# Latent attention: the values products of key chunks 0 and 1, and of 3 and 4, issued in pairs

## The diff under test

The values product of chunk 3 moves from the first slot to the second, right ahead of that of chunk 4, and that of chunk 0 from the third slot to the fourth, right ahead of that of chunk 1. Nothing else changes; the products, their order among themselves and all waits stay.

```diff
@@ -2123,8 +2123,6 @@
                         maxima(nxt, 0)
                     if new is not None:
                         project_q(new)
-                    if old is not None:
-                        values(old, 3)
 
                     if nxt is not None:
                         maxima(nxt, 1)
@@ -2138,6 +2136,7 @@
                         squares_q(new)
                         project_ka(new)
                     if old is not None:
+                        values(old, 3)
                         values(old, 4)
                         sums(old, new)
 
@@ -2152,8 +2151,6 @@
                     if new is not None:
                         squares_ka(new, old)
                         project_kb(new)
-                    if now is not None:
-                        values(now, 0)
 
                     if nxt is not None:
                         maxima(nxt, 5)
@@ -2167,6 +2164,7 @@
                         squares_kb(new)
                         project_v(new)
                     if now is not None:
+                        values(now, 0)
                         values(now, 1)
```

## The program it belongs to

```python
# x = ctx_1024 (4, 77, 128), latents = layernorm(x) (4, 512, 128), 16 heads of 64
xn = layernorm(x, ln_x_g, ln_x_b)
ln = layernorm(latents, ln_l_g, ln_l_b)
q = (ln @ Wq).reshape(b, m, h, d).transpose(0, 2, 1, 3)
kv = jnp.concatenate([xn @ Wkv, ln @ Wkv], axis=1)      # 77 + 512 = 589 keys
kv = kv.reshape(b, n + m, 2, h, d)
k = kv[:, :, 0].transpose(0, 2, 1, 3)
v = kv[:, :, 1].transpose(0, 2, 1, 3)
qn = rmsnorm(q, qn_g) * scale
kn = rmsnorm(k, kn_g)
sim = jnp.einsum('bhid,bhjd->bhij', qn, kn)
attn = jax.nn.softmax(sim.astype(jnp.float32), axis=-1)
out = jnp.einsum('bhij,bhjd->bhid', attn, v)
out = out.transpose(0, 2, 1, 3).reshape(b, m, h * d)
return out @ Wout + bout
```

## Where the time went without the edit

| | before |
|---|---|
| time, median of 3 runs | 1609.73 us (1602.86 to 1611.27) |
| the profiled execution: its own time, and its span | 1608.09 us, 1606.3 us |
| mean granted TensorE clock | 0.913 |
| TensorE busy, whole span | 1349.8 us (84%) |
| VectorE, ScalarE, GpSimd busy, whole span | 803.4, 738.7, 510.7 us |
| values products (L2042), 640 matmuls | 172.4 us busy, mean 617 ns |
| reductions of the maxima (L2271), 256 | 197.0 us busy, mean 770 ns |

### One profiled run, no edit

The page is one execution under the profiler, slowest core; times in us unless marked ns, Lnnn a source line. Parts: engine busy times, 40 slices in busy tenths (PEclk is TensorE's granted clock), DMA queues, the critical chain, the costliest instruction groups (busy, mean ns, idle before and its releaser), DMA issues. The chain is left out here.

```text
span 1606.3 us, 19887 instructions
## 1 busy us (share of the span) xinstructions
PE 1349.8 (84%) x6747; PEld 585.0 (36%) x6747; DVE 803.4 (50%) x1568; ACT 738.7 (46%) x1442; POOL 510.7 (32%) x465
## 2 busy tenths in 40 slices
PE   5878688658946999999999999999856894787998
PEld 2223322324523333333333333433234562222443
DVE  4856687342334555545554555555252222741555
ACT  4455435343424566556565566566332343344221
POOL 0100360025510355445454455355405651100000
PEclk9989899569976899999999999999968996899899
DMA  8400400628531000000000000000031113001460
GB/s 258 167 14 1 121 1 1 231 84 296 195 94 60 0 1 1 1 1 1 1 1 0 1 1 0 1 1 1 0 140 37 44 41 93 3 1 52 107 139 20
DMA packets 46848, 88.79 MB, mean 55 GB/s; under 512 B 7639, under 2 KB 27991, under 8 KB 45847
## 3 DMA queue, kind: packets, MB, share of 16 engines
q1 hardware_dynamic: 42206, 78.20, 15.6%
q0 software_dynamic: 4544, 9.32, 2.1%
HBM read 79.56 MB, written 11.08 MB: 56 GB/s over the span
## 5 line engine op out<-in xcount | busy, mean ns | idle before, releaser
L2271 DVE TENSOR_REDUCE a_nmp<-a_SP 128x2 bf16<-128x590 f32 (+1 forms) x256 | 197.0, 770 | 267.5 <-PE a_SP L2024 265.6
L2199 ACT ACTIVATE a_prob<-a_TP 128x512 f32<-128x512 f32 x256 | 138.9, 594 | 156.4 <-PE a_TP L2012 155.4
L2042 PE MATMUL a_O<-a_prob,a_V 128*64 128x512 f32 (+1 forms) x640 | 172.4, 617 | 0.6 <-DVE a_on L2309 0.6
L2009 PE MATMUL a_TP<-a_qn,a_kn 64*128 64x512 f32 (+1 forms) x640 | 166.3, 597 | 0.5 <-DVE a_negm L2334 0.5
L2356 POOL TENSOR_TENSOR a_acc<-a_acc,a_prob 128x512 f32<-128x512 f32 x128 | 158.5, 1270 | 3.2 <-DVE a_acc L2322 1.6
L2346 POOL TENSOR_TENSOR a_acc<-a_prob 128x512 f32<-128x512 f32 x64 | 79.8, 1266 | 206.8 <-ACT a_prob L2199 206.8
L672 DVE TENSOR_REDUCE a_nm<-a_SP 128x6 bf16<-128x462 f32 x144 | 78.3, 579 | 40.5 <-PE a_SP L372 24.4
L2024 PEld LDWEIGHTS a_SP<-a_knb,a_qnb 64*128 64x128 bf16 x512 | 24.8, 93 | 163.3 <-issue 86.7
L834 POOL TENSOR_TENSOR a_biasQk<-a_biasQ,a_negQ 128x1232 bf16<-128x1232 f32 x12 | 32.3, 2710 | 148.8 <-DVE a_negQ L730 130.1
L2024 PE MATMUL a_SP<-a_knb,a_qnb 64*128 64x295 bf16 (+1 forms) x512 | 76.5, 295 | 3.2 <-DVE a_nmp L2271 2.6
L2454 POOL DMA_INDIRECT f_xs<-token_rows,f_slot_in x32 | 30.9, 966 | 109.1 <-DVE f_slot_in L2533 95.5
(11 more groups left out here) (426 smaller groups left out, 2767.4 us busy)
## 6 DMA issues: line engine op xcount, KB each, us to landing
ring_w<-in_F_w SPq DMA_DIRECT2D x64, 512.0 KB
f_wb<-routing_weights SPq DMA_DIRECT2D x6, 1024.0 KB, 9.9
f_yg<-dispatched SPq DMA_DIRECT2D x20, 256.0 KB, 4.2
a_maskT<-in_maskT SPq DMA_DIRECT2D x4, 576.0 KB
a_biasT<-in_biasT SPq DMA_DIRECT2D x1, 2304.0 KB
f_b<-in_F_b SPq DMA_DIRECT2D x1, 1664.0 KB
f_W<-in_F_w SPq DMA_DIRECT2D x1, 1536.0 KB
f_W<-in_F_w SPq DMA_DIRECT2D x1, 1408.0 KB
```

Source lines behind the costliest of these rows:

```text
L2009: nc.tensor.matmul(TP[0:hi - lo, h, :], kn[HALF[h], g % 4, lo:hi], qn[HALF[h], g % 4, :], start=True, stop=False)
L2042: mm = nc.tensor.matmul(O[HALF[h], :], V[0:n, g % 4, kc, HALF[h]], prob[0:n, kc, h, :], start=kc == 0, stop=kc == NC - 1)
L2199: nc.scalar.activation(prob[0:n, kc, h, :], TP[0:n, h, :], ACT.Exp, bias=rowneg[0:n, g // NP:g // NP + 1] if kc == 0 else 0.0)\
L2271: nc.vector.tensor_reduce(nmp[:, u // 2, u % 2, :], SP[:, :, 0:hi - lo], AX.X, ALU.max, negate=True).then_inc(s_used, 1)
```

## Forecast, written ahead of the run

The prediction took TensorE to set the pace; 0.35 us of waits less 0.20 us of saved switches gave +0.15 us a round, about +5 us over 32 rounds, hence 1613 us, range 1604 to 1623 us.

## On the chip

The kernel needs nearly the same time, 0.46% more.

| | before | after |
|---|---|---|
| time, median, measured side by side | 1608.55 us (1602.86 to 1615.8) | 1615.73 us (1609.81 to 1627.11) |
| ratio | | 1.0046, 95% interval 1.0034 to 1.0059 |
| span of the profiled execution | 1606.3 us | 1613.5 us |
| mean granted TensorE clock | 0.913 | 0.914 |
| one steady round of the attention | 18.89 us | 19.05 us |

The kernel became slower by about 7 us. The round is the distance between two runs of the instruction that combines a pair's maxima on VectorE (L2327 before, L2325 after); 26 of the 31 distances are steady rounds, and they agree within 0.02 us. (Three of the others are 7.1 us longer in both kernels, where a batch ends, and the first and the last are shorter.) From the first to the last of these marks the attention took 600.32 us before and 605.64 us after, 5.3 us more.

The account below looks back on a forecast made before the run.

Parts of the forecast that it names:

- TensorE sets the pace of the stage: In the stretch shown, TensorE was busy 149.80 of 150.00 us at granted clock 1.00; a round takes about 18.8 us.
- Maxima 5 would wait 0.2 to 0.3 us for the reduction: Third slot: without the values product, maxima 5 wait about 0.2 to 0.3 us for the DVE reduction freeing their bank.
- The exponentials of chunk 0 would hold scores 1 by 0.1 us: First slot: exponentials end at 984.22, scores 1 would be ready 0.14 us behind 984.04, so wait about 0.1 us.
- Each new pair saves 0.10 us: Values products put beside their neighbours: each pair saves a switch, 1.01 against 0.91 us, so 0.20 us a round.
- The sum: Per round, 0.35 us lost less 0.20 gained, +0.15 us; over 32 rounds about +5 us, 0.3%.
- The whole kernel: About +5 us, predicted 1613 us; chance of faster by over 0.5% 0.10, within 0.5% 0.65, slower by over 0.5% 0.25.
- The strongest way to the other side: Switches give nothing back and both waits stand in full: 32 times 0.4 us is 13 us, about 1622 us.

## Afterwards

### Why the prediction was right

The kernel became slower by 7.2 us, forecast was about 5 us. The main cause of the measured outcome: the values product of chunk 0, about 1.01 us of TensorE work, had stood ahead of maxima 5 (the sixth piece of the row maxima, `maxima(nxt, 5)`), behind the projections of keys and context values, and covered the time in which VectorE normalizes the output and then reduces maxima 4. Maxima 5 need the PSUM bank that this reduction frees. With the product gone from there, TensorE waits 0.27 us for that reduction in every round, at a granted clock of 1.00, in a stage where it had no gap. Where the reduction was put ahead of the normalization and nothing else was altered, the round fell from 19.05 to 18.79 us and the kernel from 1.0046 to 0.9977 of the time before.

Point by point:

- **TensorE sets the pace of the stage.** Right. It was busy 149.80 of 150.00 us before and 148.46 after, and every tenth that a round of TensorE gained or lost came out in the kernel's time, up to about 2 us: with rounds of 18.74, 18.79, 18.94, 19.01, 19.05 and 19.15 us (18.89 before) the kernels took 0.9972, 0.9977, 1.0015, 1.0022, 1.0046 and 1.0064 of the time before, in the same order.
- **Maxima 5 would wait 0.2 to 0.3 us for the reduction.** Right, 0.27 us. It could be read before: the reduction ended 0.21 us behind the point at which the values product started, and 0.05 us more pass between its end and the start of maxima 5 (991.59 and 991.64).
- **The exponentials of chunk 0 would hold scores 1 by 0.1 us.** Right as far as it went, 0.09 us. The prediction's own rows give 0.04 us (the exponentials end at 984.22, scores 1 would be ready at 984.18); rounding this up to 0.1 was not reasoned, and it fits because TensorE starts 0.06 us behind the end of the exponentials. But the step was not complete: after this wait the fp32 matmuls of scores 1 took 0.96 us to their bf16 part instead of 0.86, another 0.10 us. With the product of chunk 3 moved alone this ate the gain: 0.19 us lost, 0.15 won, and the round rose from 18.89 to 18.94 us.
- **Each new pair saves 0.10 us.** Too small. The product taken out freed 1.01 us and the one added beside its neighbour took 0.86, so a pair saves 0.15 us. The 0.10 came from comparing a product ahead of bf16 work with one ahead of fp32 sums; two products next to each other are closer still. With the product of chunk 0 moved alone and its wait removed by the early reduction, the round was 0.15 us shorter than before and the kernel took 0.9972 of the time.
- **The sum.** +0.15 us was predicted from 0.35 lost less 0.20 gained; +0.16 was measured from 0.46 lost (0.27, 0.09 and 0.10) less 0.30 gained. Both sides were 0.1 us too small, and the errors cancelled: that the sum is so close is luck, though the wait that decides it was foreseen.
- **The whole kernel.** +5 us was predicted (the forecast of 1613 us fits this added to the 1608.09 us of the profiled execution; added to the median of 1609.73 us it would be 1614.5). From the marks of the rounds the attention took 5.3 us longer, in one execution of each kernel, and the median rose by 7.2 us (the interval of the ratio gives 5.5 to 9.5 us). The 2 us between are not explained. A small part may be the clock: among the runs on record of one and the same kernel, a mean granted clock lower by 0.001 goes with about 1 us more, and the runs of the changed kernel had 0.9116 in the mean, those of the kernel before, in the experiments, 0.9125. This is an estimate; whether the change lowers the clock elsewhere was not tested. The ratio of 1.0046 lies within the 0.5% that the forecast gave the best chance, but its interval reaches to 1.0059.
- **The strongest way to the other side,** no switch gain and about 1622 us, did not come true: the switches gave more, not less. (Its 0.4 us a round is more than the two waits of 0.35 us that it names; these would give 11 us and about 1621.)

The Trainium skill says in Perfetto Trace Analysis, in Optimization Strategy under Identifying Performance Opportunities, that one should find the gaps of the most contended engine, see which semaphore and which instruction end them, and make that dependency start sooner; and that a gap which repeats for a stretch can mean that there isn't enough room for buffers in SBUF or PSUM. The trace agrees with the first: TensorE waited for the reduction 30 times between 560 and 1140 us (0.20 us idle in the round shown, 0.27 us from start to start), the line named the reduction, and an earlier start of that reduction removed the gap from the steady rounds. The second fits the program, in which the maxima have one buffer, but a second one was not tried, so no run here shows it.

### What to carry to other kernels

On a saturated in-order engine, an independent piece of work between a producer's trigger and the consumer's need is cover. Before moving it, take the releaser's end in the trace and subtract the start of the piece to be moved; what is positive is the new wait, once per round, here with some 0.05 us more between the releaser's end and the start behind it (0.21 us read before, 0.27 measured). Grouping like work does save the switch (0.15 us a pair here), so the question is which spot still has cover to spare, and whether the other engine can do the wanted result first, as it could here once nothing else needed the later one. And judge such a change by the length of the repeated round: one profile of each kernel had placed the whole difference in another stage.

### What the runs showed that was not expected

- A wait of TensorE cost more than its own length in one place: 0.09 us of wait ahead of scores 1 was followed by a scores group 0.10 us longer (0.96 instead of 0.86 us from its start to its bf16 part). The same group behind maxima that did not have to wait took 0.86 us (scores 2, from 988.67 to 989.53). Ahead of maxima 5, which are bf16, the wait of 0.27 us came alone, and the scores group behind them kept its 0.86 us. The traces show one difference: the first weights of the scores were loaded 0.14 us ahead of their first matmul before (985.05 and 985.19), and 0.01 us ahead behind the wait (982.85 and 982.86), while behind maxima 5 they were again 0.13 us ahead (991.65 and 991.78). That the late weights make the group longer fits this, but was not tested.
- The granted clock rose to full at different times in the two profiles (0.84 against 0.98 in the stretch 520 to 560 us) though the mean over the whole span was the same (0.913 and 0.914). In the stage behind the attention, whose program is the same in both kernels, the two profiles differ by 7.2 us (441.5 and 448.7 us from the table load at 1164.8 us to the end), and the granted clock was lower there in the profile after: 0.81, 0.83 and 0.92 from 1164.8 to 1300, to 1450 and to 1606 us, against 0.84, 0.85 and 0.94 before. A difference of this size between two single profiles does not show where the change acts.
- Two instructions off TensorE's path became longer with nothing changed in them: VectorE's addition of chunk 0's exponentials took 1.86 us instead of 1.28, and one cast on GpSimd 1.13 us instead of 0.68. Before, they overlapped by 0.14 us (995.99 to 997.27 and 995.45 to 996.13), after, the cast lies wholly within the addition (993.88 to 995.74 and 994.07 to 995.20). The cause was not tested, and no wait of TensorE came of it here.
